# Row maxima, routing weights and the second bias transposed and multiplied as float16

**Profiler page.** How to read it: one execution, slowest core, us unless ns; L and a number is a source line. 1 busy time by engine, 2 the same in 40 slices (tenths; PEclk the granted TensorE clock), 3 DMA queues, 4 the chain that set the end, 5 groups by cost and what they waited for, 6 DMA issues and landing times.

```text
span 239.5 us, 8446 instructions; the slowest of 8 cores (236.4 to 239.5 us)
## 1 busy us (share of the span) xinstructions
PE 228.9 (96%) x3050; PEld 169.2 (71%) x3050; DVE 173.6 (72%) x314; ACT 147.2 (61%) x223; POOL 171.0 (71%) x137
## 2 busy tenths in 40 slices
PE   6988799899999999999999999999998899999995
PEld 6823367556656755765675666888998798899994
DVE  1889579579788788878878899855557459766433
ACT  2376775576576766766667656667544366677671
POOL 5479899899586876768775879894444465876662
PEclk9999999999999999999999999999999799999999
DMA  4966656846009335231600610000000000000000
GB/s 125 259 199 151 143 125 193 234 100 176 18 14 229 50 90 129 71 90 41 160 3 4 164 38 3 3 3 0 3 3 3 5 1 3 3 0 27 3 0 25
DMA packets 11031, 17.31 MB, mean 72 GB/s; under 512 B 2024, under 2 KB 6128, under 8 KB 10992
## 3 DMA queue, kind: packets, MB, share of 16 engines
q1 hardware_dynamic: 10864, 16.76, 27.4%
q10 hardware_dynamic: 128, 0.02, 0.1%
HBM read 7.06 MB, written 0.26 MB: 31 GB/s over the span
## 4 chain that ended last, share of the span: by engine, by line
PE 84%; SPq 5%; DMA 3%; issue 3%; ACT 2%; DVE 1%; ACTq 0%; POOL 0%; DVEq 0%; POOLq 0%
PE psum L534 10%; PE psum L538 10%; PE psum L500 10%; PE psum L577 6%; PE psum L579 6%; PE psum L575 6%; PE psum L476 3%; PE psum L742 3%; PE psum L743 3%; PE psum L744 3%; PE psum L719 3%; PE psum L718 3%; PE psum L722 3%; DMA q_both<-mrow 3%; PE psum L462 2%
## 5 line engine op out<-in xcount | busy, mean ns | idle before, releaser
L1009 POOL TENSOR_TENSOR probs_lo<-probs 128x1024 f16<-128x1024 f32 x49 | 97.8, 2004 | 37.0 <-ACT probs L869 36.0
L1093 DVE TENSOR_REDUCE mcol<-psum 128x1 f32<-128x1024 f32 x64 | 77.2, 1219 | 13.9 <-PE psum L500 12.2
L869 ACT ACTIVATE probs<-psum 128x1024 f32<-128x1024 f32 x64 | 65.5, 1025 | 29.4 <-PE psum L534 25.8
L575 PE MATMUL psum<-v_ext,probs 128*128 128x65 f16 x512 | 54.5, 194 | 0.0
L577 PE MATMUL psum<-v_ext,probs 128*128 128x64 f16 x512 | 54.4, 196 | 0.0
L579 PE MATMUL psum<-v_ext,probs_lo 128*128 128x65 f16 x512 | 54.2, 192 | 0.0
L575 PEld LDWEIGHTS psum<-v_ext,probs 128*128 128x128 bf16 x512 | 48.2, 98 | 5.8
L577 PEld LDWEIGHTS psum<-v_ext,probs 128*128 128x128 bf16 x512 | 48.1, 98 | 5.6
L579 PEld LDWEIGHTS psum<-v_ext,probs_lo 128*128 128x128 f16 x512 | 48.0, 99 | 0.0
L1027 POOL TENSOR_TENSOR h_lo<-h 128x256 f16<-128x256 f32 x48 | 29.9, 632 | 13.9 <-ACT h L903 12.9
L903 ACT ACTIVATE h<-psum,cols_sb 128x256 f32<-128x256 f32 x64 | 30.0, 475 | 15.6 <-PE psum L722 15.3
(11 more groups left out here) (119 smaller groups left out, 423.8 us busy)
## 6 DMA issues: line engine op xcount, KB each, us to landing
stage<-late SPq DMA_DIRECT2D x9, 512.0 KB, 6.1
k_stack<-k_nat SPq DMA_DIRECT2D x32, 128.0 KB, 2.4
q_both<-q_nat SPq DMA_DIRECT2D x16, 128.0 KB, 2.5
k_one<-k_nat SPq DMA_DIRECT2D x16, 128.0 KB, 2.4
stage<-w_rest SPq DMA_DIRECT2D x3, 384.0 KB, 7.2
q_both<-q_nat SPq DMA_DIRECT2D x16, 64.0 KB, 2.4
xb<-x SPq DMA_DIRECT2D x2, 256.0 KB, 4.2
stage<-w_first SPq DMA_DIRECT2D x3, 128.0 KB, 4.7
```

Of the source, the lines that this page charges most:

```text
L575: pe.matmul(o, ph, v[:, 0:HEAD + 1], start=(kt == 0 and t == 0), stop=False, skip_group_check=True)
L869: nc.scalar.activation(probs[:, g % RING, :], unit_banks(("scores", g)).rearrange("p a b -> p (a b)"), ACT.Exp, scale=SCALE).then_inc(s_ex ...
L1009: nc.gpsimd.tensor_tensor(probs_lo[:, g % RING, :], p, high_half(p), ALU.subtract).then_inc(s_lop, 1)
L1093: nc.vector.reduce_max(mcol[:, pair % 2, h, t:t + 1], unit_banks(("max", m)), AX.XY).then_inc(s_red, 1)
```

**Starting point.**

| what | before |
|---|---|
| median of 3 runs (lowest to highest) | 241.7 us (241.27 to 242.1) |
| the profiled execution's own time | 241.01 us |
| span of its slowest core (of all cores) | 239.5 us (236.4 to 239.5) |
| TensorE matmuls busy | 228.9 us, 96% |
| VectorE busy | 173.6 us, 72% |
| ScalarE busy | 147.2 us, 61% |
| GpSimd busy | 171.0 us, 71% |
| chain that ended last, TensorE's share | 84% |
| chain, next largest: the DMA issue queue of SyncE | 5% |
| mean granted TensorE clock, core shown | 0.993 |

**Computes.**

```python
q = einsum('bsd,dhk->bshk', layernorm(x), Wq) + bq     # k, v alike; 16 heads of 64
scores = einsum('bqhk,bshk->bhqs', q, k) * scale
attn = softmax(scores, axis=-1)
...
logits = einsum('bsd,de->bse', input_emb, Wr) + br      # 8 experts
routed = softmax(logits) * mask_of_the_top_2
routed = routed / routed.sum(axis=-1, keepdims=True)
h = relu(einsum('bsd,edh->ebsh', input_emb, W1) + b1[:, None, None, :])
expert_out = einsum('ebsh,ehd->ebsd', h, W2) + b2[:, None, None, :]
return einsum('bse,ebsd->bsd', routed, expert_out)
```

**Modification.** The maxima are written as float16 and transposed with a float16 identity. The routing weights are split into a float16 high and low part and stored as a stack (high at column 0, low at 32, high again at 64), and the second bias as a stack with high, high and low parts at the same rows, so that one float16 transpose and one float16 matmul over 72 rows per tile give the three terms. New are: two more loads of `b2`, a clearing of both stacks, the float16 identity, two GpSimd operations in `add_rows`, and three VectorE operations behind each routing.

```diff
+HIGH_A, LOW_B, HIGH_C = 0, 32, 64
+STACK_ROWS = HIGH_C + EXPERTS
...
-        mcol, mrow = sb("mcol", [P, 2, 2, QT], F32), sb("mrow", [QT, 2, 2, P], F16)
+        mcol, mrow = sb("mcol", [P, 2, 2, QT], F16), sb("mrow", [QT, 2, 2, P], F16)
...
-        rT = sb("rT", [EXPERTS, QUERIES], F32)
+        rt_stack, rT = sb("rt_stack", [P, QT, STACK_ROWS], F16), sb("rT", [STACK_ROWS, QUERIES], F16)
...
-            sp.dma_start(b2_sb[:], dram["b2"]).then_inc(s_small, 16)
+            sp.wait_ge(s_b2_clear, 1)
+            for r in (HIGH_A, LOW_B, HIGH_C):
+                sp.dma_start(b2_sb[r:r + EXPERTS, :], dram["b2"]).then_inc(s_small, 16)
...
-                pe.transpose(psum[0:QT, 7, 0:P], mcol[:, pair % 2, h, :], ident[:]).then_inc(s_mt, 1)
+                pe.wait_ge(s_ident16, 1)
+                pe.transpose(psum[0:QT, 7, 0:P // 2].bitcast(F16), mcol[:, pair % 2, h, :], ident16[:]).then_inc(s_mt, 1)
...
-                    ins = pe.transpose(psum[0:EXPERTS, 6, t * P:(t + 1) * P], rt[:, HT * a + t, :], ident[:])
+                    ins = pe.transpose(psum[0:STACK_ROWS, 6, t * P // 2:(t + 1) * P // 2].bitcast(F16),
+                                       rt_stack[:, HT * a + t, :], ident16[:])
...
+                pe.wait_ge(s_b2_low, 1)
                 for t in range(HT):
                     ins = pe.matmul(psum[:, 6, t * P:(t + 1) * P], rT[:, (HT * a + t) * P:(HT * a + t + 1) * P],
-                                    b2_sb[:], start=True, stop=True)
+                                    b2_stack[:], start=True, stop=True)
...
+            nc.gpsimd.memset(b2_sb[:], 0.0).then_inc(s_b2_clear, 1)
             pool.wait_ge(s_half, 1)
             pool.wait_ge(s_ident, 1)
+            nc.gpsimd.tensor_copy(ident16[:], ident[:]).then_inc(s_ident16, 1)
...
+                nc.gpsimd.tensor_copy(b2_stack[:], b2_sb[:]).then_inc(s_b2_high, 1)
+                pool.wait_ge(s_b2_high, 1)
+                c = slice(HIGH_C, HIGH_C + EXPERTS)
+                nc.gpsimd.tensor_tensor(b2_stack[c, :], b2_sb[c, :], b2_stack[c, :], ALU.subtract).then_inc(s_b2_low, 1)
+                pool.wait_ge(s_b2_low, 1)
...
+            nc.vector.memset(rt_stack[:], 0.0).then_inc(s_stack_clear, 1)
...
-                nc.vector.tensor_tensor(rt[:, tt, :], wsel[:, tt, :], rs[:, 3, tt].unsqueeze(2).to_broadcast(wide),
-                                        ALU.mult).then_inc(s_rt, 1)
+                link(nc.vector.tensor_tensor(rt[:, tt, :], wsel[:, tt, :],
+                                             rs[:, 3, tt].unsqueeze(2).to_broadcast(wide), ALU.mult))
+                dve.wait_ge(s_stack_clear, 1)
+                high = rt_stack[:, tt, HIGH_A:HIGH_A + EXPERTS]
+                nc.vector.tensor_copy(high, rt[:, tt, :])
+                nc.vector.tensor_copy(rt_stack[:, tt, HIGH_C:HIGH_C + EXPERTS], rt[:, tt, :]).then_inc(s_rt_high, 1)
+                dve.wait_ge(s_rt_high, a + 1)
+                nc.vector.tensor_tensor(rt_stack[:, tt, LOW_B:LOW_B + EXPERTS], rt[:, tt, :], high,
+                                        ALU.subtract).then_inc(s_rt, 1)
```

More of the change, by code:

```diff
@@ L208, in build_program @@
         psum = stack.enter_context(nc.psum_tensor("psum", [P, 8, 512], F32))
-        ident = sb("ident", [P, P], F32)
+        ident, ident16 = sb("ident", [P, P], F32), sb("ident16", [P, P], F16)
         xb = sb("xb", [P, KT, P], F32)
@@ L215, in build_program @@
         rows = sb("rows_sb", [P, ROWS], F32)
-        wr_sb, b2_sb = sb("wr_sb", [P, EXPERTS], F32), sb("b2_sb", [EXPERTS, P], F32)
+        wr_sb, b2_sb = sb("wr_sb", [P, EXPERTS], F32), sb("b2_sb", [STACK_ROWS, P], F32)
+        b2_stack = sb("b2_stack", [STACK_ROWS, P], F16)
         neg_half = sb("neg_half", [P, KT], F32)
@@ L261, in build_program @@
         s_late = [sem(f"late_loaded{i}") for i in range(SLOTS_STAGE)]
+        s_ident16, s_b2_clear, s_b2_high, s_b2_low = (sem(n) for n in ("ident16_ready", "b2_cleared", "b2_hi_ready",
+                                                                       "b2_lo_ready"))
+        s_stack_clear, s_rt_high = sem("routing_stack_cleared"), sem("routing_hi_ready")
         s_ident0, s_ident, s_half = sem("ident_cleared"), sem("ident_ready"), sem("neg_half_ready")
@@ L829, in rows_of_max @@
                     act.wait_ge(s_row[h], 16 * (pair - 1))
-                nc.scalar.activation(mrow[:, pair % 2, h, :], psum[0:QT, 7, 0:P], ACT.Copy,
+                nc.scalar.activation(mrow[:, pair % 2, h, :], psum[0:QT, 7, 0:P // 2].bitcast(F16), ACT.Copy,
                                      bias=HEADROOM / SCALE, scale=-1.0).then_inc(s_mr, 1)
@@ L893, in routing_copy @@
                 act.wait_ge(s_rtt, a + 1)
-                nc.scalar.activation(rT[:, a * HALF:(a + 1) * HALF], psum[0:EXPERTS, 6, 0:HALF],
+                nc.scalar.activation(rT[:, a * HALF:(a + 1) * HALF], psum[0:STACK_ROWS, 6, 0:HALF // 2].bitcast(F16),
                                      ACT.Copy).then_inc(s_rts, 1)
@@ L922, in gpsimd_program @@
                                     pattern=[[-1, P]], channel_multiplier=1).then_inc(s_ident, 1)
+            nc.gpsimd.memset(b2_sb[:], 0.0).then_inc(s_b2_clear, 1)
             pool.wait_ge(s_half, 1)
             pool.wait_ge(s_ident, 1)
+            nc.gpsimd.tensor_copy(ident16[:], ident[:]).then_inc(s_ident16, 1)
+            pool.wait_ge(s_b2_clear, 1)
+            pool.wait_ge(s_ident16, 1)
             two_ones = float(np.array([1, 1], np.float16).view(np.float32)[0])
@@ L980, in add_rows @@
             def add_rows():
-                pool.wait_ge(s_small, 48)
+                pool.wait_ge(s_small, 80)
+                nc.gpsimd.tensor_copy(b2_stack[:], b2_sb[:]).then_inc(s_b2_high, 1)
[3 more added lines that the diff above has]
+                pool.wait_ge(s_b2_low, 1)
                 pool.wait_ge(s_xT, 2)
@@ L1151, in attention_step @@
                     close_context(g - LAG)
-            dve.wait_ge(s_small, 48)
+            dve.wait_ge(s_small, 80)
             def attn_norm(a):
```

**Predicted.** TensorE, busy 96% of the span, was taken as the bound. Savings of 2.1 us (maxima transposes), 1.2 us (second bias) and 0.2 us (routing transposes) sum to 3.5 us; less 0.9 us, 239.1 us, range 237.6 to 241.0 us.

**Outcome.** The kernel now needs 0.76% more time.

| | before | after |
|---|---|---|
| median of 17 runs each | 241.41 us | 243.15 us |
| lowest to highest | 240.58 to 242.65 us | 242.0 to 246.39 us |
| ratio after / before (95% interval) | | 1.0076 (1.0055 to 1.0098) |
| profiled execution: own time, span of its slowest core | 241.01, 239.5 us | 243.7, 242.1 us |
| spans of all cores | 236.4 to 239.5 us | 237.9 to 242.1 us |

What follows compares the result with a forecast made beforehand.

Steps and rivals of the forecast that it cites:

- In float16 its 128 columns should cost 0.055 us: Transpose of the maxima between two float16 products: 0.055 us instead of about 0.21 us, saving about 2.1 us in all.
- The second bias: Second-bias products on TensorE: 0.73 us in four passes becomes 0.12 us, saving 0.6 us in each half, 1.2 us in all.
- The routing split: First half's routing weights: three further small operations use up the slack and may hold TensorE for up to 0.3 us.
- its deductions: 0.9 us taken off the 3.5 us sum, after weighing held routing and added GpSimd work.
- GpSimd's added work near 50 us: About 0.6 us more on GpSimd, packed until 63 us, pushes context products late; with the held routing, 242.6 us.

**Why the prediction was wrong.**

**The step that failed: "In float16 its 128 columns should cost 0.055 us, as other 128-column float16 matmuls do."** From it came a saving of 0.15 us at each of 14 maxima transposes, 2.1 of the 3.5 us. The price was taken from float16 matmuls with 128 columns of weights; this one has four. Measured, the change made the step with such a transpose 0.14 us longer (2.144 to 2.281 us for the first head of a pair) and not 0.15 us shorter. The stretch of attention that holds twelve of the sixteen became 1.33 us longer, most of the kernel's 1.8; the start-up ahead of it was 0.66 us longer and differs by nearly that much between executions, and the rest came out even. This is the main cause of the result. It is shown from both sides. With the maxima alone put back to float32 the steps returned to 2.144 us, that stretch became 1.74 us shorter than after (and 0.41 us shorter than before, since step 13 in it, where VectorE and GpSimd get into each other's way, had become 0.38 us shorter; last section), and the kernel took 240.48 us (ratio to before 0.9985, 0.9938 to 1.0032). With the float16 transpose kept but its weights padded from 4 to 72 columns the steps fell to 2.091 us and the kernel took 239.99 us (0.9959, 0.9926 to 0.9993). What the narrow one pays is 0.09 to 0.10 us of idle stream ahead of the transpose and as much behind it. That is the length of a weight load, 0.08 to 0.10 us, and the narrow load is recorded only at its transpose's start, the 72-column one 0.12 us earlier, during the running product. That the loads are not hidden there is the reading that fits all rows; why they are not, and whether something else holds the stream between narrow and wide weights, no run separates.

The Trainium skill, page "TensorE: Matmul & The Clock Gate", Part 2 ("What happens when you issue a matmul"), says that TensorE pulls a weight load ahead of matmuls in flight when the row groups do not conflict or the load goes to the background buffer. The traces agree for 72 and 128 columns and for float32 with 4 columns (next start 0.055 or 0.11 us behind); for float16 weights of 4 to 64 columns between 128-column ones no load ahead is seen, and which of the two conditions would fail there the traces do not show.

**The extra wait had no price in the forecast.** Each maxima transpose got a third wait instruction. Taken away from the changed kernel, it gave back 0.2 of the 1.04 us that eight such steps had lost; added to the kernel before, it cost 0.65 us over the same eight. So it is a small part of the loss.

**Even a cheap transpose would have saved less than forecast.** Padded to 72 columns it saves 0.053 us where the float32 one took 0.109 us of the stream, and in the steps with a transpose for the second head of a pair nothing (2.197 against 2.198 us). In those the wait instruction ahead of the transpose is recorded 0.14 us behind the start of the last product, in the first-head ones 0.02 us. The forecast had read 0.21 us for a float32 transpose from one second-head place; about half of that was idle time (0.03 us ahead, 0.07 us behind), and the transpose itself took 0.11 us.

**The second bias: the price was right, the place was not.** It was forecast to fall from 0.73 to 0.12 us in each half, and did (0.11 us, in both halves on all cores). In the second half the stretch around it shrank by 0.67 us, as forecast. In the first half it bought nothing: with the three VectorE operations left out there, so that only the saving remained, the stretch of ten units took 7.60 us, exactly as before. VectorE left no room there: from the end of the routing work it ran one operation behind the other for 6.5 us, before and after, up to the expert sums behind which TensorE goes on 0.86 us after their start. Before the change TensorE came to that place 0.02 us too early, with the saving it came some 0.6 us too early and waited. The prediction summed the gain as if TensorE were the limit everywhere because it is 96% busy.

**The routing split was under-sized.** Up to 0.3 us of waiting was forecast; the unit of the experts' products with the routing transpose became 0.34 us longer (0.45 us longer than without the split), and the 0.70 us that the three operations and their waits put into VectorE's sequence came back as two more stalls, so that the stretch became 0.70 us longer. The prediction looked at the slack at the first reader and not at VectorE's next deadlines. With that, the two stretches with routing and second bias came out at +0.03 us together; the sum had -1.4 us for them ahead of its deductions.

**GpSimd's added work near 50 us, named as the strongest way to a slower time, was not the cause.** Every kernel with the changed routing has it; with the maxima 72 columns wide the way up to step 12 (of 64) took 53.22 us, against 53.24 us before, and with the maxima in float32 or 72 columns wide all eight cores passed steps 12 to 20 in 20.3 to 20.4 us, against 20.7 us before.

**What to carry to other kernels.**

Price a small matmul from a row with its own shape, weight width and type included: a float16 transpose of a few columns between full-width products cost more here than the float32 one that it replaced, and padding its weights with zeros made it the cheapest (for the second head of a pair it only drew level with float32). Check with the start-to-start distances on both sides of the instruction, not with its busy time. And before a saving on the busiest engine is counted, look stage by stage whether another engine has any slack there: half of the bias saving went to an engine that was 73% busy over the whole span.

**What the runs showed of the hardware that was not expected.**

Narrow float16 weights, as above: with 4 to 64 columns there are 0.09 us of idle stream ahead of the transpose, and the next product starts 0.15 to 0.18 us behind its start; with 72 columns it starts 0.055 us behind, with 4 float32 columns 0.11 us, both with nothing idle ahead. Where between 64 and 72 columns this changes was not tried.

At step 13 (the stretch from its first score product to that of step 14) chance decides. There GpSimd's and VectorE's subtractions, both reading float32 from SBUF, are recorded as starting within 0.02 us of each other on seven of the eight cores of after, and one stands still until the other is done. After, core 0 (first fence) and core 3 (second), same kernel, same moment:

```profile
55.31 1.22 DVE L1143 TENSOR_TENSOR probs_lo<-probs 128x1024 f16<-128x1024 f32 x1
55.32 3.21 POOL L1038 TENSOR_TENSOR late_lo<-stage,late_hi 128x1024 f16<-128x1024 f32 x1
```

```profile
55.25 2.13 POOL L1038 TENSOR_TENSOR late_lo<-stage,late_hi 128x1024 f16<-128x1024 f32 x1
55.26 3.21 DVE L1143 TENSOR_TENSOR probs_lo<-probs 128x1024 f16<-128x1024 f32 x1
...
59.75 0.59 PE L549 MATMUL psum<-q_both,k_stack 128*128 128x512 f16 x2 [1.06 <-DVE mcol L1116]
```

The loser takes 3.21 us, about its own time and the winner's (1.22 us for VectorE's, 2.13 us for GpSimd's). The recorded order does not tell the winner: on core 1 GpSimd's stands first, at 54.38 against 54.39 us, and takes 3.22 us. Where VectorE loses, step 13 takes 3.93 us and not 2.72 us, since TensorE waits for a maximum. In one traced execution of each kernel, VectorE lost 1.2 us on one of eight cores of after (on another, where its operation came 0.65 us behind GpSimd's, the step took 3.30 us), on three of eight without the split, and on six of eight with the third wait taken away. The time of the kernel is that of its slowest core, so one such loss can show in it; how often it does in the executions that were not traced is not known. With the maxima in float32 or 72 columns wide VectorE came first by 0.1 us on the cores looked at (VectorE at 55.57 and GpSimd at 55.68 on core 0 with float32), and step 13 took 2.70 or 2.71 us on all eight; before, GpSimd came first by 1.0 us, VectorE's took 2.2 us, and the step 3.07 us. So part of what the float16 maxima cost or the padding gave in a single execution is this step and not the transpose. The Trainium skill, page "SBUF — State Buffer", section "SBUF: two separate sides", states that VectorE and GpSimd share a port pair under an exclusive lock: of a VectorE operation with two SBUF inputs and a GpSimd operation that reads SBUF, the one that starts first gets the pair for the whole instruction, and the other fully blocks. The two fences agree with it (3.21 us for the one that blocks); at this closeness the recorded starts do not show which was first.
